# Attention weights of layers two and four brought in during the expert stages ahead, key spreads ahead of the units

## The chip, the cores and the metric

One core of one Trainium2 chip runs the whole kernel as one launch. The metric is the device time of one execution in microseconds, median over executions. TensorE is PE in the profile (PEld its weight loads), VectorE is DVE, ScalarE is ACT, GpSimd is POOL, SyncE is SP. On this kernel SP only waits and issues DMAs, and POOL issues the indirect ones.

## The reference

The tensor `x` has 4 batches of 512 tokens of 256 values. Four layers follow each other, each an attention and a feed-forward part, both on the layer-normalised `x` and both added to it:

```
x = x + attention0(ln(x), ctx)     # 16 heads, 64 keys for each batch, softmax(q.k * tau + delta)
x = x + experts0(ln(x))            # 8 experts, the best 2 of each token, gelu
x = x + attention1(ln(x), ctx)
x = x + experts1(ln(x))            # all 8 routed and 2 shared experts, dense, silu
x = x + local_attention(ctx, ln(x))
x = x + experts2(ln(x))            # 8 experts, best 2, capacity, relu, biases
x = x + attention3(ln(x), ctx)
x = x + experts3(ln(x))            # 8 experts, best 2, capacity, silu gating
```

An attention of layers 0, 1 and 3 has four 256x256 weights (`Wk`, `Wv`, `Wq`, `Wo`) and four biases. Keys and values come from `ctx` (64 rows for each batch) and depend on nothing that the layers before compute; the queries come from `x`. In the text the attentions are called first (layer 0), second (layer 1), third (layer 2, the local one, of another form) and fourth (layer 3). Products are made of FP32 numbers split into a high part (a cast to FP32R on ACT) and a low part (the difference, on DVE), as high by high, high by low and low by high.

## The kernel before

The kernel is a list of stages. A stage is a function for each of the five engines, each engine runs its functions in the order of the list, and the engines meet at semaphores only. The order is: start, attention, router, experts, for each layer, and a last combination and store. An engine may thus be in the next stage while others are in the one before. `x_before` is what a stage is given to wait for: for the second and fourth attention it is that all results of the experts have landed in `ys_scratch` in HBM.

**Attention** (`attention`, line 385). Its opening works on what is the same for all tokens. SP waits for `x_before` (line 440), loads the router's weights, the four weights (443), the key bias (444) and, once POOL has cleared their rows (459), six bias rows (449), and then in layers 1 and 3 the expert results `y_back` (1844). POOL waits for `x_before` and clears three tiles. ACT waits for `x_before` too, casts the context (638), makes the ones (640), clears `vbd` (641), waits for all eleven loads, casts the delta row and the bias rows (644, 645) and the four weights (647). DVE subtracts to get the low parts: context, rows, four weights (function `low`, 723). PE makes the keys (512) as soon as `s_low(4)` says that context, rows, `wk` and `wv` are split, then the values (521, 523). DVE scales the keys (738), ACT casts them (649), DVE splits them.

Then come eight units of 256 tokens, as a pipeline over five engines in which DVE's order is written out (`step`, in `vector`). In layers 1 and 3 DVE first adds the two expert results of each token to `x` (1853, function `add` of `combine`): unit 0 in the first step, units 1 and 2 in the second, 3 to 5 in the third, 6 and 7 in the fourth. A unit goes through statistics (775 to 790), POOL's power (470), normalising on DVE (801), PE's turn (610), ACT's cast to the high part of `xnT` (709), DVE's split (723), the query product on PE (596, 598), ACT's cast (704) and DVE's split of `qT` (723), scores on PE (538, 541), and softmax on DVE, ACT and POOL (750, 752, 673, 758, 760, 492). The scores of a batch need its keys spread into a block layout `kbd`: four operations (500) for a batch. Those of batch 0 are on DVE in the second step, after the second unit's normalising and ahead of the splits of `qT` and `xnT`; those of the others are on POOL, batch 1 in the same step, batches 2 and 3 later.

**Router** (`router`, line 961). In layers 0 and 3 its normalising (`RouterFront`) is done in the attention's last steps; in layer 2 the router stage does it itself, for each unit DVE's statistics and variance (907 to 915), POOL's inverse (920 to 923) and ACT's normalising (928), where DVE's variance of a unit waits for POOL's inverse of the one before. SP stores the normalised tokens in four parts (980). After the logits DVE works through a long chain of small operations that ends in the tables of tokens and experts.

**Experts** (`moe`, line 1279). For 23 tiles of tokens SP loads the expert's weights, POOL gathers the tokens, ACT casts weights (1586, 1597), DVE splits them (1709, 1717), PE multiplies (1475 to 1477). The result is evicted by ACT (1664; in layer 2 by DVE, 1770) and POOL stores it by indirect DMAs (1459) to `ys_scratch`. The stage's first loads and gathers wait for the router's tables.

## Time and profile before

| | us |
|---|---|
| median of 3 runs | 1967.35 (1965.06 to 1968.75) |
| profiled execution, its own time | 1965.02 |
| its span in the profile | 1963.3 |
| PE busy | 1557.6 (79%) |
| DVE busy | 1429.8 (73%) |
| ACT busy | 904.9 (46%) |
| POOL busy | 515.1 (26%) |
| mean granted clock of PE | 0.883 |

Times in the profile are microseconds from the span's start. Roughly, the first attention is at 14 to 187, experts 0 at 217 to 484, the second attention at 484 to 660, the third at 895 to 999, the third router at 999 to 1067, experts 2 at 1067 to 1342, the fourth attention at 1342 to 1515 and the last experts at 1558 to 1940. The granted clock is a share of full speed: 1.0 is 2.4 GHz and 0.5 is 1.2 GHz, the two levels. A merged line of a timeline holds several instructions of one kind, with their whole stretch as its length. A wait's releaser is inferred from semaphores.

### The profile page before, as it was taken

The numbers are of one execution on the slowest core, as the hardware profiler recorded it, in microseconds if no ns is written. First come the engines' busy times: TensorE is split into PE (matmuls) and PEld (weight loads), VectorE is DVE, ScalarE is ACT, GpSimd is POOL, SyncE is SP. The second block draws the span as 40 slices with busy tenths as digits, with TensorE's granted clock in tenths as the row PEclk, the third lists the DMA queues.
The fourth block names the chain that finished last, engine by engine and source line by source line (L and its number), as shares of the span: only waits on it lengthen the run. The fifth ranks groups of instructions, "written<-read, shape, count | busy, mean of one in ns | idle before, by whom it ended". The sixth has DMA issues, their size and how long they took to land.

```text
span 1963.3 us, 32950 instructions
## 1 busy us (share of the span) xinstructions
PE 1557.6 (79%) x10588; PEld 1444.2 (74%) x10588; DVE 1429.8 (73%) x2898; ACT 904.9 (46%) x1765; POOL 515.1 (26%) x676
## 2 busy tenths in 40 slices
PE   2897399997588788885772999994798199999993
PEld 2786399997477677774662899994587189999993
DVE  3884788885788366666426788884885679999985
ACT  2453267664245322222231677672354167777761
POOL 2431144442153100000011344432333122333320
PEclk9997599999699789997855999997899599999997
DMA  2000477773200200000012778763000257667754
GB/s 76 1 23 22 169 235 243 243 232 97 83 1 1 80 22 0 0 0 0 1 44 83 230 238 252 236 206 111 11 12 33 89 194 247 232 228 244 247 187 147
DMA packets 176686, 235.66 MB, mean 120 GB/s; under 512 B 18424, under 2 KB 120972, under 8 KB 176588
## 3 DMA queue, kind: packets, MB, share of 16 engines
q1 hardware_dynamic: 165356, 203.74, 32.5%
q0 software_dynamic: 11232, 30.69, 4.4%
q8 instruction: 52, 0.85, 0.2%
q14 instruction: 46, 0.38, 0.1%
HBM read 210.66 MB, written 23.72 MB: 119 GB/s over the span
## 4 chain that ended last, share of the span: by engine, by line
PE 62%; DVE 18%; ACT 6%; issue 5%; POOL 4%; DMA 3%; SPq 1%; DVEq 0%; POOLq 0%; ACTq 0%
PE psum L1475 12%; PE psum L1477 12%; PE psum L1476 11%; PE psum L572 4%; PE psum L1925 3%; PE psum L1926 3%; PE psum L1927 3%; POOL probs L492 2%; PE psum L955 2%; PE psum L553 2%; DVE x L1853 2%; DVE sums L758 2%; PE psum L2135 2%; PE psum L538 1%; POOL kbd L500 1%
## 5 line engine op out<-in xcount | busy, mean ns | idle before, releaser
L1475 PE MATMUL psum<-xT_parts,w_parts 128*128 128x256 f32 x1024 | 297.6, 291 | 33.3 <-DVE xT_parts L1723 30.7
L1476 PE MATMUL psum<-xT_parts,w_parts 128*128 128x256 f32 x1024 | 294.4, 287 | 0.0
L1477 PE MATMUL psum<-xT_parts,w_parts 128*128 128x256 f32 x1024 | 294.2, 287 | 0.0
L1709 DVE TENSOR_TENSOR w_parts<-arena,w_parts 128x512 fp32r<-128x512 f32 x368 | 237.2, 686 | 66.3 <-ACT w_parts L1586 63.3
L1475 PE MATMUL psum<-w_parts,h_parts 128*128 128x256 f32 x936 | 272.4, 291 | 2.2 <-DVE w_parts L1717 2.2
L1477 PE MATMUL psum<-w_parts,h_parts 128*128 128x256 f32 x936 | 265.4, 284 | 0.0
L1476 PE MATMUL psum<-w_parts,h_parts 128*128 128x256 f32 x936 | 265.2, 283 | 0.0
L1586 ACT CAST w_parts<-arena 128x512 fp32r<-128x512 f32 x368 | 209.7, 623 | 111.1 <-DMA arena<-in_L_ffn_gate_w 37.2
L1475 PEld LDWEIGHTS psum<-xT_parts,w_parts 128*128 128x128 f32 x1024 | 201.2, 197 | 39.4 <-issue 20.6
L1476 PEld LDWEIGHTS psum<-xT_parts,w_parts 128*128 128x128 f32 x1024 | 201.6, 197 | 0.0
L1477 PEld LDWEIGHTS psum<-xT_parts,w_parts 128*128 128x128 f32 x1024 | 201.3, 197 | 0.0
L1717 DVE TENSOR_TENSOR w_parts<-arena,w_parts 128x512 fp32r<-128x512 f32 x276 | 178.0, 684 | 9.5 <-ACT w_parts L1597 9.0
L1475 PEld LDWEIGHTS psum<-w_parts,h_parts 128*128 128x128 f32 x936 | 179.9, 192 | 2.6 <-issue 2.4
L1597 ACT CAST w_parts<-arena 128x512 fp32r<-128x512 f32 x276 | 160.8, 632 | 42.8 <-PE psum L1477 39.2
L1476 PEld LDWEIGHTS psum<-w_parts,h_parts 128*128 128x128 f32 x936 | 180.2, 192 | 0.0
L1477 PEld LDWEIGHTS psum<-w_parts,h_parts 128*128 128x128 f32 x936 | 179.8, 192 | 0.0
L1459 POOL DMA_INDIRECT ys_scratch<-arena,rows_now x117 | 142.2, 1215 | 73.5 <-POOL rows_now L1455 54.3
L1741 DVE TENSOR_TENSOR h_parts<-arena,h_parts 128x512 fp32r<-128x512 f32 x220 | 149.8, 686 | 2.8
L1445 POOL DMA_INDIRECT arena<-xn_scratch,ids_now x117 | 131.4, 1123 | 72.0 <-POOL ids_now L1441 55.6
L492 POOL TENSOR_TENSOR probs<-probs,inverse 128x1024 f32<-128x1024 f32 x48 | 91.3, 1902 | 184.8 <-DVE inverse L760 184.8
L538 PE MATMUL psum<-kbd,qT 128*128 128x512 f32 x288 | 97.6, 451 | 28.1 <-DVE probs L752 14.5
L1455 POOL COPY rows_now<-pair_rows 128x2 int32 (+3 forms) x69 | 25.8, 374 | 338.2 <-ACT arena L1664 235.9
(346 smaller groups left out, 3520.2 us busy)
## 6 DMA issues: line engine op xcount, KB each, us to landing
arena<-in_L_ffn_w SPq DMA_DIRECT2D x92, 512.0 KB, 5.0
arena<-in_L_ffn_W SPq DMA_DIRECT2D x92, 512.0 KB, 5.6
arena<-in_L_ffn_gate_w SPq DMA_DIRECT2D x46, 512.0 KB, 4.6
arena<-in_L_ffn_up_w SPq DMA_DIRECT2D x46, 512.0 KB, 5.8
arena<-in_L_ffn_down_w SPq DMA_DIRECT2D x46, 512.0 KB, 4.8
y_back<-ys_scratch SPq DMA_DIRECT2D x48, 256.0 KB, 3.9
xn_scratch<-xn SPq DMA_DIRECT2D x12, 512.0 KB, 2.9
arena<-in_L_ffn_b SPq DMA_DIRECT2D x23, 128.0 KB, 3.3
```

The lines of the kernel that those rows point to most:

```text
L492: g.tensor_tensor(p, p, inverse[n].unsqueeze(2).to_broadcast([P, HEADS, KEYS]), ALU.mult)\
L538: t.matmul(bank(c), qT[k % 2][za][:, c, n * P:(n + 1) * P], kbd[zb][:, c, bass.ds(b, 1), :].rearrange("p a n -> p (a n)"), start=(za, zb) ...
L1445: g.indirect_dma_start(out=x_rows[:, s.u, n, :], out_offset=None, in_=xn_rows, in_offset=bass.IndirectOffsetOnAxis(ap=ids_now[:, s.u, n:n ...
L1459: g.indirect_dma_start(out=ys, out_offset=bass.IndirectOffsetOnAxis(ap=rows_now[:, s.u, n:n + 1], axis=0), in_=y_rows[:, s.u, n, :], in_of ...
L1475: t_eng.matmul(o, ah, bh, start=first, stop=False)
L1476: t_eng.matmul(o, ah, bl, start=False, stop=False)
L1477: return t_eng.matmul(o, al, bh, start=False, stop=last)
L1586: a.copy(in_parts[m][s.u][0].rearrange("p c f -> p (c f)")[:, quarter(q)], raw_in[m][s.u][:, quarter(q)])\
L1597: a.copy(out_parts[s.u * lead][0].rearrange("p c o -> p (c o)")[:, q * 512:(q + 1) * 512], raw_out[s.u][:, q * 512:(q + 1) * 512]).then_in ...
L1709: ins = v.tensor_tensor(lo, raw_in[m][s.u][:, quarter(q)], hi.bitcast(FP32), ALU.subtract)
L1717: ins = v.tensor_tensor(lo, raw_out[s.u][:, part], hi.bitcast(FP32), ALU.subtract)
L1741: v.tensor_tensor(h_cols(s, 1, p), of, h_cols(s, 0, p).bitcast(FP32), ALU.subtract).then_inc(s_hsplit.sem, 1)
```

## The change

- A new class `AttentionWeights` holds the loads, casts and splits of an attention's weights. For layers 1 and 3 its parts are called from the stages ahead: `clear` (bias rows, on POOL) and `load` (eleven DMAs, on SP) in the routers of layers 0 and 2, `high` (four casts on ACT) and `low` (four splits on DVE) at the start of the expert stages of layers 0 and 2. In layer 0 they are called in the attention's opening as before.
- Buffers are laid out anew in the shared memory, so that raw weights, bias rows and split weights lie where the expert stages of layers 0 and 2 keep nothing.
- In the second and fourth attention ACT's and POOL's opening waits for the last expert products (`expert_products`) instead of `x_before`; POOL waits for `x_before` after its two memsets.
- In all three attentions DVE's four key spreads of batch 0 move from the second step to the place right after the split of the keys, ahead of the first unit.
- The third attention's three norm semaphores now share those of the other attentions.

```diff
+        class AttentionWeights:
+            def __init__(self, L):
+                self.L = L
+                self.s_cleared = signal("attn_rows_cleared", 1)
+                self.s_w = signal("attn_weights", 11 * 16)
+                self.s_high, self.s_low = signal("attn_weights_high", 4), signal("attn_weights_split", 4)
+            def clear(self, g):
+                g.memset(rows_raw[:, :], 0.0).then_inc(self.s_cleared.sem, 1)
+            def load(self, sp):
+                for n, k in enumerate("kvqo"):
+                    sp.dma_start(w_raw[n], io[f"L{self.L}_xcond_W{k}"].rearrange("(c p) o -> p c o", p=P)).then_inc(self.s_w.sem, 16)
...
+                sp.wait_ge(*self.s_cleared(1))
+                for at in (0, 32):
+                    for n, k in enumerate("qvo"):
+                        sp.dma_start(rows_raw[at:at + 1, n * D:(n + 1) * D],
+                                     io[f"L{self.L}_xcond_b{k}"].rearrange("(o d) -> o d", o=1)).then_inc(self.s_w.sem, 16)
+            def high(self, a):
+                a.wait_ge(*self.s_w(11 * 16))
+                for n in range(4):
+                    a.copy(wp[n][0], w_raw[n]).then_inc(self.s_high.sem, 1)
+            def low(self, v):
+                for n in range(4):
+                    v.wait_ge(*self.s_high(n + 1))
+                    v.tensor_tensor(wp[n][1], w_raw[n], wp[n][0].bitcast(FP32), ALU.subtract).then_inc(self.s_low.sem, 1)
...
             def gpsimd(g):
+                if mixture:
+                    wait_all(g, expert_products)
+                else:
+                    weights.clear(g)
+                g.memset(zero_one[:, 0, :], 0.0).then_inc(s_clear.sem, 1)
+                g.memset(zero_one[:, 1, :], 1.0).then_inc(s_clear.sem, 1)
                 if x_before is not None:
                     wait_all(g, x_before)
-                g.memset(rows_raw[:, :], 0.0).then_inc(s_rows0.sem, 1)
-                g.memset(zero_one[:, 0, :], 0.0).then_inc(s_clear.sem, 1)
-                g.memset(zero_one[:, 1, :], 1.0).then_inc(s_clear.sem, 1)
...
             def tensor(t_eng):
                 t.wait_ge(*s_clear(3))
-                t.wait_ge(*s_low(4))
+                t.wait_ge(*s_low(2))
+                t.wait_ge(*weights.s_low(2))
...
             def scalar(a):
-                if x_before is not None:
-                    wait_all(a, x_before)
+                if mixture:
+                    wait_all(a, expert_products)
                 a.copy(ctxp[0], ctxT[:, :, :, :, :]).then_inc(s_high.sem, 1)
...
-                a.wait_ge(*s_w(11 * 16))
+                a.wait_ge(*weights.s_w(11 * 16))
...
-                for n in range(4):
-                    a.copy(wp[n][0], w_raw[n]).then_inc(s_high.sem, 1)
+                if not mixture:
+                    weights.high(a)
...
                 low(kt_low, kt, kt_high).then_inc(s_low.sem, 1)
-                v.wait_ge(*s_low(7))
+                v.wait_ge(*s_low(3))
+                for z in range(2):
+                    for c in range(DC):
+                        spread_keys(v, z, c, 0).then_inc(s_kbd.sem, 1)
...
-                    if first(i) and k == 1:
-                        v.wait_ge(*s_low(7))
-                        for z in range(2):
-                            for c in range(DC):
-                                spread_keys(v, z, c, 0).then_inc(s_kbd.sem, 1)
...
@@ router, sync @@
                     for i in range(B):
                         sp.wait_ge(*front.s_norm(TPB * i + TPB))
+                        if i == 0 and next_weights:
+                            next_weights.load(sp)
                         sp.dma_start(xn_rows.rearrange("(t p) d -> p t d", p=P)[:, TPB * i:TPB * i + TPB, :],
@@ router, gpsimd @@
                     for u in range(UNITS):
                         front.inverse(g, u)
+                        if u == 0:
+                            next_weights.clear(g)
+                elif next_weights:
+                    next_weights.clear(g)
@@ moe @@
+            products_done["last"] = [s_mm2[u](half[u]) for u in range(2)]
...
+                if next_weights:
+                    next_weights.high(a)
...
+                if next_weights:
+                    next_weights.low(v)
```

## Rows read from the trace of the kernel before

**Rows 1.** The page, chain that ended last, shares by engine:
```profile
PE 62%; DVE 18%; ACT 6%; issue 5%; POOL 4%; DMA 3%; SPq 1%; DVEq 0%; POOLq 0%; ACTq 0%
```

**Rows 2.** Chain of waits, second attention's joint (start us, us, what):
```profile
493.96 0.69 DVE wk L723
494.65 0.61 DVE wv L723
...
495.40 2.92 PE psum L512 x12
...
500.63 0.89 DVE x L1853 x2
...
515.28 4.10 DVE kbd L500 x4
519.38 0.60 DVE qT L723
```

**Rows 3.** Timeline of that joint (start us, us, engine, line, operation, [idle before <-releaser]):
```profile
481.39 0.97 POOL L1459 DMA_INDIRECT ys_scratch<-arena,rows_now  x1 [0.30 <-issue]
...
485.43 1.04 ACT L641 COPY vbd<-zero_one 128x1024 f32<-128x1024 f32 x1
...
491.47 0.41 ACT L644 CAST rows<-delta_q 128x256 fp32r<-128x256 f32 x1 [5.00 <-DMA rows_raw<-in_L_xcond_bo]
...
505.34 1.04 PE L610 MATMUL psum<-ident,xnb 128*128 128x128 f32 x4 [3.49 <-DVE xnb L801]
...
516.49 0.58 ACT L709 CAST xnT<-psum 128x512 fp32r<-128x512 f32 x1 [4.71 <-PE psum L610]
```

**Rows 4.** Timeline, fourth attention's joint:
```profile
1339.23 0.97 POOL L1459 DMA_INDIRECT ys_scratch<-arena,rows_now  x1 [0.30 <-issue]
...
1357.31 1.79 DVE L1853 SCALAR_TENSOR_TENSOR x<-y_back,best,x 128x256 f32<-128x256 f32 x4
...
1373.11 0.58 ACT L709 CAST xnT<-psum 128x512 fp32r<-128x512 f32 x1 [4.71 <-PE psum L610]
```

**Rows 5.** Instructions of line 500 on DVE (ns min/median/max):
```profile
L500 DVE TENSOR_TENSOR kbd<-kt_high,head_of x6: 1524/1524/1525, 40.4 to 1373.3; 128x512 fp32r<-128x512 f32 x6
L500 DVE TENSOR_TENSOR kbd<-kt_low,head_of x6: 676/677/679, 43.3 to 1375.3; 128x512 fp32r<-128x512 f32 x6
```

**Rows 6.** Instructions of tile y_back, its loads:
```profile
DMA to landing us min/median/max: 2.7/3.9/6.2
```

**Rows 7.** Timeline, first attention:
```profile
34.37 0.66 PE L610 MATMUL psum<-ident,xnb 128*128 128x128 f32 x4 [1.05 <-DVE xnb L801]
...
45.27 1.65 PE L538 MATMUL psum<-kbd,qT 128*128 128x512 f32 x3 [4.04 <-DVE qT L723]
...
54.29 1.90 POOL L492 TENSOR_TENSOR probs<-probs,inverse 128x1024 f32<-128x1024 f32 x1 [6.56 <-DVE inverse L760]
55.32 1.23 DVE L752 TENSOR_TENSOR probs<-psum,top 128x1024 f32<-128x1024 f32 x1
...
60.11 1.08 DVE L790 TENSOR_SCALAR var_eps<-moments 128x2 f32<-128x2 f32 x1
```

**Rows 8.** Timeline, starts of the expert stages of layers one and three:
```profile
222.13 1.14 ACT L1586 CAST w_parts<-arena 128x512 fp32r<-128x512 f32 x2 [33.85 <-DMA arena<-in_L_ffn_w]
...
1071.49 1.29 DVE L1709 TENSOR_TENSOR w_parts<-arena,w_parts 128x512 fp32r<-128x512 f32 x2 [4.46 <-ACT w_parts L1586]
```

**Rows 9.** Timeline, third router:
```profile
1001.69 0.17 DVE L915 TENSOR_SCALAR token_rows<-token_rows 128x2 f32<-128x2 f32 x1
...
1001.95 0.21 POOL L920 TENSOR_SCALAR token_rows<-token_rows 128x2 f32<-128x2 f32 x1 [0.67 <-DVE token_rows L915]
```

**Rows 10.** Windows (stretch, us, busy of PE, PEld, DVE, ACT, POOL, PEclk, DMA, GB/s):
```profile
521.00:660.00 139.00, 119.19 (x679) 104.15 (x678) 105.18 (x208) 61.28 (x121) 49.99 (x51) 0.93 0.02 5
```

More of the change, by code:

```diff
@@ L204, in build @@
             vbd = vbd_t[:, :]
-            wp = [both(f"w{k}", DC, D) for k in "kvqo"]
-            ctxp = both("ctx_parts", DC, B, 2, KEYS)
+            total_t, inverse_t, top_t = (at_sb(k, [P, 2, HEADS]) for k in ("sums", "inverse", "top"))
+            total, inverse, top = ([z[:, n, :] for n in range(2)] for z in (total_t, inverse_t, top_t))
+            pad("rows_raw", ROWS_RAW_AT - 9216 - 96)
+            rows_raw = at_sb("rows_raw", [P, 3 * D])
+            zero_one = at_sb("zero_one", [P, 2, 256])
+            qT = [both(f"qT{k}", DC, 2 * P) for k in range(2)]
+            pad("w_raw", W_RAW_AT - ROWS_RAW_AT - 768 - 512 - 2048)
+            w_raw_t = at_sb("w_raw", [P, 4, DC, D])
+            w_raw = [w_raw_t[:, n] for n in range(4)]
             pT_t = [at_sb(f"probsT{k}", [P, PAIRS, 2 * P]) for k in range(2)]
             pT = [t[:, :, :] for t in pT_t]
-            qT = [both(f"qT{k}", DC, 2 * P) for k in range(2)]
             xnT, hT = (both(k, DC, 2 * P) for k in ("xnT", "headsT"))
@@ L216, in build @@
             ones_full = at_sb("ones_full", [P, 2 * P], FP32R)
-            rows_raw = at_sb("rows_raw", [P, 3 * D])
-            w_raw_t = at_sb("w_raw", [P, 4, DC, D])
-            w_raw = [w_raw_t[:, n] for n in range(4)]
-            zero_one = at_sb("zero_one", [P, 2, 256])
+            ctxp = both("ctx_parts", DC, B, 2, KEYS)
             kt_t, kt_low_t = at_sb("kt", [P, DC, B * KEYS]), at_sb("kt_low", [P, DC, B * KEYS])
@@ L223, in build @@
             kt, kt_low, kt_high = kt_t[:, :, :], kt_low_t[:, :, :], kt_high_t[:, :, :]
-            probs_t, top_t = at_sb("probs", [P, 2, HEADS * KEYS]), at_sb("top", [P, 2, HEADS])
-            probs, top = ([z[:, n, :] for n in range(2)] for z in (probs_t, top_t))
+            probs_t = at_sb("probs", [P, 2, HEADS * KEYS])
+            probs = [probs_t[:, n, :] for n in range(2)]
             xnb_t = at_sb("xnb", [P, 2, 2, D])
             xnb = [xnb_t[:, n] for n in range(2)]
-            total_t, inverse_t = at_sb("sums", [P, 2, HEADS]), at_sb("inverse", [P, 2, HEADS])
-            total, inverse = ([z[:, n, :] for n in range(2)] for z in (total_t, inverse_t))
+            token_rows = at_sb("token_rows", [P, 64])
+            pad("w", ARENA + W_SPLIT_AT - 30528)
+            wp = [both(f"w{k}", DC, D) for k in "kvqo"]
             y_back_t = at_sb("y_back", [P, 16, D])
@@ L387, in attention @@
+        products_done = {}
+        def attention(L, front, weights, x_before, x_here=None, mixture=None):
             load, add, s_comb = mixture or (None, None, None)
+            expert_products = products_done["last"] if mixture else None
             LINKS = 4 + 2 + 4
-            io_w = {k: io[f"L{L}_xcond_W{k}"] for k in "kvqo"}
-            s_w = signal("attn_weights", 11 * 16)
-            s_rows0 = signal("attn_rows_cleared", 1)
-            s_high = signal("attn_high_parts", 6 + 2)
@@ L588, in step @@
                         if first(i) and k == 1:
-                            t.wait_ge(*s_low(6))
+                            t.wait_ge(*weights.s_low(4))
                         t.wait_ge(*s_xT(u + 1))
@@ L730, in vector @@
                 low(rows[32:33, D:4 * D], rows_raw[32:33, :], rows[32:33, D:4 * D]).then_inc(s_low.sem, 1)
-                for n in range(4):
-                    v.wait_ge(*s_high(n + 3))
-                    low(wp[n][1], w_raw[n], wp[n][0]).then_inc(s_low.sem, 1)
+                if not mixture:
+                    weights.low(v)
                 if x_here is not None:
@@ L959, in logits, with router @@
                 ins.then_inc(self.s_lg_ps.sem, 1)
-        def router(L, front, x_before):
+        def router(L, front, x_before, next_weights=None):
             nonlocal s_xn_out
@@ L2263, in layer_experts @@
         def layer_experts(L):
[L2264 removed]
+            return {0: lambda: moe(0, "gelu", io["L0_ffn_w1"], io["L0_ffn_w2"], routed=x_done, next_weights=weights),
                     1: lambda: dense_experts([io[f"L1_ffn_routed_{k}"] for k in ("w1", "w3", "w2")],
@@ L2279, in build @@
             else:
-                parts = [lambda: attention(L, front, x_done, s_x_in(16) if L == 0 else None, combine() if L else None)]
+                here = weights if L else AttentionWeights(0)
+                parts = [lambda: attention(L, front, here, x_done, s_x_in(16) if L == 0 else None, combine() if L else None)]
+            weights = AttentionWeights(L + 1) if L in (0, 2) else None
             if 2 * L + 1 < stages:
-                parts += [lambda: router(L, front, x_done), layer_experts(L)]
+                parts += [lambda: router(L, front, x_done, weights), layer_experts(L)]
             for make in parts:
```

41 lines of the change are left out of this document (18 added, 23 removed).

## The prediction

> **What bounds the kernel now.** The page's chain of waits comes first: PE is 62% of it, DVE 18%, ACT 6% [rows 1]. The reader is to see that no engine bounds the whole: the expert stages hang on PE, the attentions on a chain that goes round DVE, ACT, POOL and PE. The change touches the joints between stages, so the next view is the chain at the joint ahead of the second attention: two weight splits (0.69 and 0.61), 2.92 us of key products, and only at 500.63 does DVE add the first expert outputs to x [rows 2]. The third view, the timeline of that joint, shows what stands ahead of these. POOL issues the last store at 481.39, free at 482.36; then all wait for its landing, SP issues eleven weight and bias loads, and ACT casts the rows only at 491.47, after 5.00 us idle for the last bias [rows 3]. So these 19 us are a latency chain in which nearly nothing needs the stored rows. The fourth attention has the same joint [rows 4].
>
> **Joint of the second attention.** Eleven loads, four casts and four splits leave it, and the rest of the opening (context parts, zeros and ones, rows) now waits for the last expert product, not for the store to land. POOL comes last, as both its store issues stay ahead: free at 482.36, first memset at 482.40, second by 482.71 (0.31 each). From the second memset to the clearing of values on ACT it was 0.66 (484.77 to 485.43), so that starts at 483.37, takes 1.04, and the rows' cast starts at 484.43 instead of 491.47 [rows 3]. The context's cast and split start at ACT's last eviction and are shorter than that. From the rows' cast to the first add it was 9.16 us (491.47 to 500.63). Out of this go the two weight splits ahead of the key products, 1.33 us with a gap of 0.03 [rows 2]; into it come DVE's four key spreads. Without POOL beside it one took 0.68, at a pitch of 0.64 [rows 5]: 2.56, and 2.60 with the wait ahead. 9.16 - 1.33 + 2.60 = 10.43, and the first add starts at 494.86: **5.8 us** earlier.
>
> Is y_back there by then? Its loads stood behind the eleven; now they start where the first of those stood, at 484.65 [rows 3], the second half 0.5 later, at some 485.2. From issue to landing took 2.7 to 6.2 us, 3.9 in the middle [rows 6], so it is there by 491.4 at the latest: 3.5 us to spare.
>
> **The spreads' old place.** In the second attention they were 4.10 us of the chain [rows 2], but not all comes back. With them gone DVE ends the second unit's normalising at 515.28 (old times), splits qT at once, and then waits: PE's turn and ACT's cast of xnT end at 516.49 + 0.58 = 517.07 [rows 3], the split takes 0.68, and the next adds start at 517.75. They started at 515.28 + 4.10 + 0.60 + 0.60 = 520.58 [rows 2]: **2.8 us**. The new bound is PE's turn and ACT's cast. POOL's own spreads run beside this before and after alike. No row shows qT's split beside them. DVE's spread there took 1.52 against 0.68 [rows 5]; such a delay on both splits would cost 1.7 us and leave 1.1. The row nearest in form is DVE's subtraction that reads PSUM as the splits do: 1.23 us for 1024 elements with POOL's multiplication beside it, just twice a split's 0.6 [rows 7]. I take 2.8; the ends are 1.1 and 4.1.
>
> **Fourth attention.** POOL ends at 1339.23 + 0.97 = 1340.20, the rows' cast starts 2.07 later (as 482.36 to 484.43) at 1342.27, and the first add 10.43 on, at 1352.70 instead of 1357.31: **4.6 us**, less than at the second since SP's loads took less there. The spreads' old place lay as in the second: ACT's cast of xnT stands 15.80 us behind the first add (1373.11), there 15.86 (516.49), so I take **2.8 us** again [rows 3, 4].
>
> The key products took 0.24 each at both joints [rows 2], PE at its lower level after a pause of some 17 us. The pause is now some 8.6 us (478.4 to 487). The turn at 505.34 was slow after 3.49 us already, 1.04 for four against 0.66 at 34.37 [rows 3, 7]. So I leave them slow. At the higher level (twelve at half the time) they would give 1.4 us more at each joint.
>
> **First attention.** Nothing is loaded earlier, but the spreads move ahead of the first unit, which with all behind it comes 2.6 us later. The second normalising ended at 40.52 (scores at 45.27, less 0.04, qT's split 0.61 and the spreads' 4.10) [rows 7]. Now PE's scores wait for that plus the second turn. With PE as quick as before this is 40.52 + 2.6 + 0.04 + 0.66, scores at 43.85: 1.4 us gained. But PE's pause ahead of the first turn grows from 1.05 to 3.6 us, which at the second attention made turns take 1.04. Then each of the two turns has 0.4 more, scores are at 44.65, and **0.6 us** is gained, which I take; the ends are 1.4 and, with both splits held up, -0.5.
> The Trainium skill ("TensorE: Matmul & The Clock Gate", Part 1: The HAM clock gate) has an idle array fall back to the lower of its two levels, which speaks against this part of the change: by it 0.6 us, and by the quick turn of the old order 1.4. The slow turn after 3.49 us agrees with it.
>
> **What the expert stages pay.** SP: the eleven loads are issued in the router stage ahead of SP's four stores of xn, and in the first router SP also waits for POOL to clear the bias rows, after POOL's last inverse. The last store waited for a tile that needs this inverse anyway, so it is late by the memset's 0.74, some issues and at most three stores, under 12 us. The gathers need it only once the router is through: ACT was idle 33.85 us by then, since 188.3 [rows 8]. Nothing, and 12 us spare for more than that. ACT's four casts: it has those 33.85 us; nothing. DVE's four splits, 2.7 us, stand between the router's last operation and the first expert split; there DVE waits for expert weights, 4.46 us in the third layer (the shorter of the two) [rows 8]. Nothing; were that cover gone, 2.7 us in either layer.
> Third router: POOL's memset (0.74) falls between the first and second inverse, in a loop DVE-POOL-DVE of 1.83 us that is on the chain. POOL was idle 0.67 us there, up to 1001.95; the memset would end at about 1002.04, 0.1 us too late. DVE's tensor_scalar at 1001.69 [rows 9] falls beside it, and a like one took 1.08 instead of 0.17 beside POOL's multiplication [rows 7]. If it is held to 1002.04, POOL starts at 1002.04 + 0.17 + 0.08: **0.3 us** lost, which I take; 0.1 is the other end.
> The Trainium skill ("SBUF — State Buffer", Who interferes with whom) says that a tensor_scalar in a two-port mode and a GpSimd operation keep each other out for a whole instruction. It speaks against the change: by it 0.3, without it 0.1. No row here shows it for a memset.
>
> **Sum.** 5.8 + 2.8 + 4.6 + 2.8 + 0.6 - 0.3 = 16.3 us. The profiled execution took 1965.0 us (span 1963.3), so one like it takes 1948.7. It is 2.3 under the median of the runs shown, 1967.35; that comes to **1951.0 us**, 0.8% less. No later stage starts at a fixed time; all that follows moves along.
>
> **Rivals.** Splits held by POOL: 1.7 us less in each mixing attention and nothing gained in the first, 12.3 in all, 1955.0. For it the spread at 1.52, against it the PSUM row [rows 5, 7].
> No cover at the expert starts: 2.7 us twice, 1956.4. For it: 2.7 go into 4.46. Against it: the first cast there waits for a DMA.
> y_back late: if its rows came only when DVE could start before, the joints would give nothing, and 2.8 + 2.8 + 0.6 - 0.3 = 5.9 stays, 1961.4. It would need 15 us from issue; 6.2 was the longest [rows 6].
> The other side: PE's clock stays low into the units, as new pauses stand ahead of them. Over the second attention's units PE was busy 119 us at a granted clock of 0.93 [rows 10], 15 us a unit; a unit at half the clock costs up to 15 more. From about 1.1 units on it eats the gain; three would make it 1996. For it: the clock was low at every joint. Against it: 0.93 was granted there after longer pauses.
>
> **Chances.** Forecast 0.71, held splits 0.11, no cover 0.07, y_back late 0.05, low clock 0.04, and 0.02 that nothing moves. The forecast's ends are 22.7 us (spreads 4.1 twice, key products 1.4 twice, first attention 1.4, memset 0.1) and 11.8: 1944.6 and 1955.5. With the no-cover case and 2 us by which medians wander the range is 1944.5 to 1957.5. A difference under 0.2% (3.9 us) can't be told from none. Faster 0.71 + 0.11 + 0.07 + 0.05, less 0.01 for what may come together, 0.93; same 0.03; slower 0.04.
>
> **What would show it.** In the new profile the first add of the second attention comes some 13.5 us after POOL's last store issue instead of 19.2; DVE is idle ahead of it for rows and key products alone; the four spreads stand ahead of it at 0.64 each; between the second normalising and the next adds DVE waits 1.2 us for ACT's xnT; the casts and splits of attention weights stand ahead of the first expert ones. I am wrong if DVE waits for y_back at the first add, if qT's split takes over 1 us, if the first expert split starts later after its cast than before, or if the units' granted clock is under 0.9.

## The result and the profile after

The changed kernel takes 1949.83 us (median of 4 runs, 1947.65 to 1954.41) against 1966.74 us (1965.06 to 1968.75) for the kernel before: a ratio of 0.9919, 95% interval [0.9906, 0.9932]. 1951.0 was predicted, with 1944.5 to 1957.5 as range. The profiled execution took 1949.94 us, with a span of 1948.2.

Timeline of the changed kernel at the second attention's joint (start us, us, engine, line, operation, [idle before <-releaser]); it answers to [rows 2, 3]:
```profile
476.59 0.59 ACT L1701 COPY arena<-psum 128x512 f32<-128x512 f32 x1 [5.17 <-PE psum L1514]
...
478.15 1.22 DVE L756 TENSOR_TENSOR ctx_parts<-ctxT,ctx_parts 128x1024 fp32r<-128x1024 f32 x1 [9.64 <-ACT ctx_parts L671]
478.29 1.93 POOL L1496 DMA_INDIRECT ys_scratch<-arena,rows_now  x1 [0.79 <-POOL rows_now L1492]
480.52 0.97 POOL L1496 DMA_INDIRECT ys_scratch<-arena,rows_now  x1 [0.30 <-issue]
...
482.42 1.04 ACT L674 COPY vbd<-zero_one 128x1024 f32<-128x1024 f32 x1
483.36 0.40 ACT L677 CAST rows<-delta_q 128x256 fp32r<-128x256 f32 x1
...
485.91 2.90 PE L545 MATMUL psum<-ctx_parts,wk 128*128 128x256 f32 x12 [9.36 <-issue]
...
491.14 1.29 DVE L532 TENSOR_TENSOR kbd<-kt_high,head_of 128x512 fp32r<-128x512 f32 x2
492.35 1.29 DVE L532 TENSOR_TENSOR kbd<-kt_low,head_of 128x512 fp32r<-128x512 f32 x2
493.55 1.79 DVE L1894 SCALAR_TENSOR_TENSOR x<-y_back,best,x 128x256 f32<-128x256 f32 x4
```
The rows' cast on ACT follows the clearing of values without a pause, where it had been idle 5.00 us for a bias [rows 3]. The four spreads stand ahead of the first add. One thing was not foreseen: of POOL's last two store issues, which took 0.97 each in the kernel before, the first now takes 1.93, beside DVE's context split of 1.22.

Three rows of the kernel before at this joint that the prediction draws on and [rows 3] does not hold (484.65 is where the first of the eleven loads is issued, 484.77 the memset from which the 0.66 is counted), with the last eviction:
```profile
478.42 0.58 ACT L1664 COPY arena<-psum 128x512 f32<-128x512 f32 x1 [5.17 <-PE psum L1477]
...
484.65 0.39 SPq L443 DMA_DIRECT2D w_raw<-in_L_xcond_Wk  x1
484.77 0.31 POOL L461 MEMSET zero_one<- 128x256 f32 x1
```

Changed kernel, the third adds of that attention, where the spreads had stood:
```profile
508.29 0.68 DVE L756 TENSOR_TENSOR qT<-psum,qT 128x512 fp32r<-128x512 f32 x1
...
509.57 0.59 ACT L742 CAST xnT<-psum 128x512 fp32r<-128x512 f32 x1 [4.71 <-PE psum L643]
...
510.19 0.69 DVE L756 TENSOR_TENSOR xnT<-psum,xnT 128x512 fp32r<-128x512 f32 x1 [1.23 <-ACT xnT L742]
510.80 3.50 DVE L1894 SCALAR_TENSOR_TENSOR x<-y_back,best,x 128x256 f32<-128x256 f32 x8
```
qT's split takes 0.68 beside POOL's spreads, so it isn't held, and DVE waits 1.23 us for ACT's xnT.

**Where the time went, stretch by stretch.** The next table cuts each profile at nine points that a row shows: PE's first key product, the end of each router (the last operation on `ids`), PE's last expert product, and DVE's first add of expert outputs to x. Each figure is the difference of two start times in us. The second and third profiles of the kernel before and a second one of the changed kernel come from the runs below.

| stretch | before | again | third | changed | again | predicted gain | first pair's gain |
|---|---|---|---|---|---|---|---|
| start to first key product | 26.18 | 25.52 | 25.21 | 26.30 | 25.88 | 0 | -0.1 |
| first attention, first router | 190.82 | 189.86 | 190.96 | 187.43 | 187.14 | 0.6 | 3.4 |
| first expert stage | 261.10 | 261.03 | 261.11 | 262.55 | 263.18 | 0 | -1.5 |
| last product to first add, second attention | 22.53 | 21.56 | 21.85 | 17.28 | 17.28 | 5.8 | 5.3 |
| first add to third router's end | 565.08 | 565.76 | 567.38 | 563.22 | 563.09 | 2.5 | 1.9 |
| third layer's expert stage | 270.13 | 270.23 | 270.85 | 269.73 | 269.73 | 0 | 0.4 |
| last product to first add, fourth attention | 21.47 | 21.66 | 21.65 | 16.80 | 16.80 | 4.6 | 4.7 |
| first add to fourth router's end | 198.01 | 198.73 | 198.13 | 195.77 | 195.78 | 2.8 | 2.2 |
| fourth layer's expert stage | 379.28 | 379.57 | 380.32 | 380.23 | 380.11 | 0 | -1.0 |
| to the end | 28.66 | 28.61 | 28.11 | 28.88 | 28.39 | 0 | -0.2 |

16.3 us were predicted, and 15.1 came (1963.3 to 1948.2). The total hides misses of opposite sign: the first attention brought 2.8 us more than forecast, while the first expert stage took 1.5 us and the fourth 1.0 that had been put at nothing, the second attention's joint gave 0.5 less, and the two stretches behind the joints gave 0.6 less each. That 1951.0 came so near to 1949.83 is in part luck.

### The profile page after: what moved, and what is told of

Its sections match the earlier page's. It is cut to its first block, busy times and chain, and to the rows that moved or that the text cites. A ratio compares the mean times of both kernels' runs of the same rounds, so it can differ in the third digit from the quotient of the medians.

```text
span 1948.2 us, 32950 instructions
## 1 busy us (share of the span) xinstructions
PE 1556.2 (80%) x10588; PEld 1443.0 (74%) x10588; DVE 1424.7 (73%) x2898; ACT 904.7 (46%) x1765; POOL 520.0 (27%) x676
## 4 chain that ended last, share of the span: by engine, by line
PE 62%; DVE 18%; ACT 6%; issue 5%; POOL 5%; DMA 3%; SPq 1%; DVEq 0%; POOLq 0%; ACTq 0%
PE psum L1512 12%; PE psum L1514 12%; PE psum L1513 12%; PE psum L605 4%; PE psum L1966 3%; PE psum L1967 3%; PE psum L1968 3%; POOL probs L524 2%; PE psum L985 2%; PE psum L586 2%; DVE x L1894 2%; DVE sums L793 2%; PE psum L2176 2%; PE psum L571 1%; POOL kbd L532 1%
```

## The experiments

The first four kernels ran on one chip, the next four on another, the last three on a third, each group beside the kernel before (1967.25, 1965.82, 1970.62 us).

### The weights alone
```diff
 # DVE, first unit of an attention: spreads back in their old place
-                for z in range(2): for c in range(DC): spread_keys(v, z, c, 0)  # ahead of the units
+                    if first(i) and k == 1: ... spread_keys(v, z, c, 0)         # in the second step
```


> The changed kernel with DVE's four key spreads of batch 0 back in the second step, in all three attentions; the weights still come in ahead. Theory (the joints are a chain, the two parts add): without the spreads ahead of it the first add of the second attention starts 2.6 us sooner after POOL's last store issue, 10.4 instead of 13.0 us, and the third group of adds comes 2.8 us later relative to the first; the first attention falls back to its old timing, 2.8 us. Total about 13.5 us faster than the kernel before, 3.3 slower than the changed one: ratio 0.993. Rival 1 (the spreads fill a wait for y_back): the first add does not start sooner, DVE waits there for y_back's landing, and the gain is 2.6 us less at each joint, about 8 us. Rival 2 (most of the gain comes from the spreads): under 6 us faster than before.

1954.5 us, ratio 0.9933 [0.9912, 0.9954], which is 12.8 us under the kernel before. From the last product to the first add it takes 14.86 and 14.37 us, 7.7 and 7.1 less than before: the joints gain that much, and the changed kernel spends 2.4 of it on the spreads that now stand in them. The first attention takes 190.56, as before. And this is the kernel that settles the rival of a late y_back:
```profile
480.56 1.93 POOL L1498 DMA_INDIRECT ys_scratch<-arena,rows_now  x1 [0.79 <-POOL rows_now L1494]
482.80 0.97 POOL L1498 DMA_INDIRECT ys_scratch<-arena,rows_now  x1 [0.30 <-issue]
...
493.41 1.80 DVE L1896 SCALAR_TENSOR_TENSOR x<-y_back,best,x 128x256 f32<-128x256 f32 x4
```
The first add stands 10.61 us behind the last store issue, against 13.03 in the changed kernel. In the latter y_back had been there for over 2 us when it was needed.

### The spreads alone
```diff
 # kernel before, DVE
+                for z in range(2): for c in range(DC): spread_keys(v, z, c, 0)
```


> The kernel before with only the four key spreads moved ahead of the first unit. Theory: at the second and fourth attention 2.6 us are paid ahead of the first add and 2.8 come back at the old place, so +0.2 each; at the first attention the trace of the changed kernel had a lead of 1.4 us at the first scores and 2.8 after some units, as PE's clock was high for those scores. Total 3 to 4 us faster than before, ratio 0.998. Rival 1 (PE falls to its low level ahead of the first turn in the first attention, as the prediction had it): 0.6 there, 1 us in all, not to be told from none. Rival 2 (the spreads' full 4.1 us come back): 4.1 - 2.6 at each, over 4.5 us in all.

1963.43 us, ratio 0.9985 [0.9975, 0.9995], 3.8 us under the kernel before by the medians and 3.0 by the ratio; with the 12.8 of the weights the medians give 16.6, and both together brought 16.9. In the second attention the first add comes 24.37 us behind the last product (22.53 before), and the rest up to the router's end is 2.2 shorter; in the fourth it is 24.10 (21.47 before) and 2.6 shorter. So within a mixing attention the move is worth 0.4 us and nothing: the gain behind the joint is paid in the joint. Its worth lies in the first attention, 187.29 us instead of 190.82.

### Opening gated on the landed store again
```diff
-                    wait_all(g, expert_products)      # POOL; the same for ACT
+                    wait_all(g, x_before)
```


> The changed kernel, in which ACT's and POOL's opening waits again for the stored expert results instead of the last products. Theory: the rows' cast then starts 2.4 us after the landing instead of 0.4, so the first add is 2.0 us later after the landing; but POOL's store issue isn't slowed by the context split beside it (1.93 and 1.34 back to 0.97), which gives 1.0 and 0.4 back. Net 1.0 to 1.6 us slower at each of two joints, 2.6 in all against the changed kernel, still 14 faster than before: ratio 0.993. Rival (the gate is what made the gain): over 4 us lost at each joint, ratio 0.996 or more. Rival 2 (the slow store issue is nothing of the context split): POOL's two issues stay at 1.93 and 1.34.

1952.31 us, ratio 0.9932 [0.9909, 0.9956]. The joints take 18.14 and 18.24 us, 0.86 and 1.44 more than in the changed kernel, and both store issues are at 0.97 again, since DVE's split has moved away from them:
```profile
478.12 0.97 POOL L1496 DMA_INDIRECT ys_scratch<-arena,rows_now  x1 [0.79 <-POOL rows_now L1492]
479.39 0.97 POOL L1496 DMA_INDIRECT ys_scratch<-arena,rows_now  x1 [0.30 <-issue]
```
So of the 5.3 us that the joint gained, 4.4 are the eleven loads, casts and splits, less the spreads, and 0.9 the earlier gate. The gate is worth more by itself: from the last store issue to the first add it takes 14.85 us here and 13.03 in the changed kernel, 1.8 less, and the slower issue takes half of that back.

### DVE's context split behind POOL's stores
```diff
+                v.wait_ge(*s_clear(2))                # DVE, ahead of the context's split
```


> The changed kernel, in which DVE's context split waits for POOL's second memset, so that it runs behind POOL's last store issues. Theory (DVE's split with two SBUF inputs holds up POOL's descriptor writing): the first of the last two store issues falls from 1.93 to 0.97 us at the second attention and from 1.34 to 0.97 at the fourth, the memsets and with them the first add come 1.0 and 0.4 us earlier, 1.3 us in all faster than the changed kernel. Rival (a slow issue is chance, as issues of 1.2 us are common in the expert stage): the issue times don't follow the split, no change beyond 0.3 us at either joint.

1951.93 us, ratio 0.9925 [0.9905, 0.9946]. Timeline at the second attention's joint:
```profile
477.38 0.97 POOL L1497 DMA_INDIRECT ys_scratch<-arena,rows_now  x1 [0.79 <-POOL rows_now L1493]
478.66 0.97 POOL L1497 DMA_INDIRECT ys_scratch<-arena,rows_now  x1 [0.31 <-issue]
...
480.24 1.22 DVE L756 TENSOR_TENSOR ctx_parts<-ctxT,ctx_parts 128x1024 fp32r<-128x1024 f32 x1 [12.63 <-POOL zero_one L491]
```
Nothing but the split's place was changed, and the issue is back from 1.93 to 0.97; the joint takes 16.32 instead of 17.28. So the slow issue cost 0.96 us there, and without it the joint would have given 6.2. At the fourth attention the issue had taken 1.34 and the joint falls from 16.80 to 16.42. The median is no lower for it: in this kernel's profile the stretch from the second attention's first add to the third router's end took 1.2 us more than in the changed one (564.37), that behind the fourth's first add 1.8 (197.61), and the fourth expert stage 1.8 (382.00); more on these below.

The Trainium skill ("SBUF — State Buffer", Who interferes with whom) says that a DVE instruction with two inputs in SBUF contends with a GpSimd instruction that reads SBUF; it infers that descriptor generation is left alone by such a `tensor_tensor`, as that needs the write side. The second part and this measurement differ, 0.97 us without the split beside it and 1.93 with it, and the measurement decides.

### Zeros and ones set during the router
```diff
 # POOL, opening
-                g.memset(zero_one[:, 0, :], 0.0).then_inc(s_clear.sem, 1)
-                g.memset(zero_one[:, 1, :], 1.0).then_inc(s_clear.sem, 1)
 # POOL, router stage ahead
+                if next_weights:
+                    next_weights.constants(g)
```


> The zeros and ones that ACT's clearing of values waits for are set by POOL in the router stage ahead of the second and fourth attention, no longer behind its last store issue. Everything else is the changed kernel. Theory (the POOL-ACT chain of the opening sets the first add): in the changed kernel the rows' cast stood at 483.36, some 3.9 us behind ACT's clearing path from POOL's last memset; without it ACT clears values as soon as its own evictions are through (about 478.5), the rows' cast comes at about 479.5 to 480, and the first add 3 to 3.9 us earlier at each joint, about 6 to 7.8 us for both: 1942 to 1944 us. Rival A (y_back becomes the bound): y_back was issued at 483.81, and with 2.7 to 6.2 us to landing it is there at 486.5 to 490, so the first add is held to that only with the slow landings; then 3 us at most in all the rest. Rival B (two memsets in the routers cost as much as they save, since the routers' loop is itself on the chain): 0.6 us lost in each router, and at most 5 us gained. Rival C (the gain is given back in the expert stages, whose starts varied by 1 to 4 us between executions): first add earlier, the time the same within 2 us.

1947.57 us, ratio 0.9907 [0.9892, 0.9922]; the changed kernel had 1948.68 on the same chip. Timeline at the same joint:
```profile
478.00 0.59 ACT L1708 COPY arena<-psum 128x512 f32<-128x512 f32 x1 [5.17 <-PE psum L1521]
...
480.68 0.40 ACT L682 CAST rows<-delta_q 128x256 fp32r<-128x256 f32 x1
...
481.94 1.17 POOL L1503 DMA_INDIRECT ys_scratch<-arena,rows_now  x1 [0.30 <-issue]
...
490.87 1.79 DVE L1901 SCALAR_TENSOR_TENSOR x<-y_back,best,x 128x256 f32<-128x256 f32 x4
```
From the last eviction to the rows' cast it takes 2.68 us instead of 6.77, and from the last product to the first add 13.19 and 12.71 instead of 17.28 and 16.80: 4.09 at both joints, where the theory had 3 to 3.9. The time misses the 1942 to 1944 us that were to follow from it. So POOL's two store issues and two memsets bounded the joint of the changed kernel. DVE still isn't idle ahead of the add; y_back does not bound here either.

Of these 8.2 us the span kept 2.9 and the median 1.1. The profile says where the rest of the span's went: first attention and router 189.07 instead of 187.43 (1.6), second attention to third router 564.12 instead of 563.22 (0.9), fourth attention to fourth router 197.55 instead of 195.77 (1.8), fourth expert stage 382.14 instead of 380.23 (1.9), while the other stretches give 1.0 back together. Beside the first two the profile shows a lower clock of PE, 0.73 instead of 0.98 over ten microseconds of the first units, and 0.92 instead of 0.96 over 50 us of the second attention. The windows of this kernel (stretch, us, busy of PE, PEld, DVE, ACT, POOL, PEclk, DMA, GB/s):
```profile
42.00:52.00 10.00, 8.60 (x37) 7.23 (x38) 7.25 (x14) 2.63 (x4) 3.20 (x4) 0.73 0.00 0
599.00:649.00 50.00, 45.71 (x267) 41.30 (x266) 26.54 (x55) 21.73 (x43) 13.81 (x17) 0.92 0.00 1
```
and of the changed kernel:
```profile
42.00:52.00 10.00, 7.45 (x41) 5.73 (x39) 8.64 (x17) 3.29 (x5) 4.30 (x5) 0.98 0.00 0
601.00:651.00 50.00, 45.70 (x276) 41.26 (x275) 27.45 (x57) 22.64 (x44) 13.83 (x17) 0.96 0.00 1
```
4% of 50 us are 2, more than the 0.9 that were lost there. Taken over 50 us that begin 107.5 us behind the first add, the clock is 0.93 in the kernels with joints of 16.32 and 13.19 us (the latter also in the combined kernel below), and 0.95 to 0.98 in the other ten profiles. The weights alone, with a joint of 14.86 us, are among these ten (0.95), so an earlier first add does not by itself bring the lower clock on; what does stays open. What the fourth attention and the fourth expert stage lost stays open: over the 40 us from the latter's first products the clock was 0.87 here, but also in a profile of the kernel before whose stage took 379.57.

### Weight splits behind the first expert splits
```diff
 # DVE, start of an expert stage
-                if next_weights:
-                    next_weights.low(v)
 ...
+                    if k == 0 and next_weights:
+                        next_weights.low(v)
```


> DVE's four splits of attention weights are moved from between the router's last operation and the first expert split to behind the first expert splits. Everything else is the changed kernel. Theory (the splits beside POOL's copy of ids_now and its first gather issue slow these, 0.18 to 0.71 us and about 0.97 to 1.33 us, and so delay the first expert rows): ids_now's copy is back at about 0.2 us, the gather's issue at about 1 us, the first turn of the expert stage comes 0.8 to 1.4 us earlier in layers one and three, and the time is 1.5 to 3 us less, about 1947 to 1948. Rival (DMA landings set the start of the expert stage, and vary from execution to execution): POOL's operations are short again, but the lead that the expert stages give back stays between 0 and 4 us without a pattern, and the time is the same within 2 us.

1949.48 us, ratio 0.9916 [0.9903, 0.993]: no difference to the changed kernel, where 1.5 to 3 us had been expected. The rows are clear all the same. Start of the first expert stage in the changed kernel:
```profile
213.72 0.18 DVE L1244 TENSOR_SCALAR ids<-arena 128x39 int32<-128x39 f32 x1
213.94 0.69 DVE L420 TENSOR_TENSOR wk<-w_raw,wk 128x512 fp32r<-128x512 f32 x1
213.97 0.71 POOL L1478 COPY ids_now<-ids 128x2 int32<-128x2 int32 x1 [37.56 <-DVE ids L1244]
...
217.24 0.95 POOL L1482 DMA_INDIRECT arena<-xn_scratch,ids_now  x1 [0.30 <-issue]
...
219.42 2.62 DVE L1748 TENSOR_TENSOR w_parts<-arena,w_parts 128x512 fp32r<-128x512 f32 x4 [2.99 <-ACT w_parts L1623]
...
224.99 1.11 PE L1522 MATMUL psum<-ident,arena 128*128 128x128 f32 x4 [14.05 <-DMA arena<-xn_scratch,ids_now]
```
and with the splits later:
```profile
213.89 0.18 DVE L1244 TENSOR_SCALAR ids<-arena 128x39 int32<-128x39 f32 x1
214.14 0.18 POOL L1478 COPY ids_now<-ids 128x2 int32<-128x2 int32 x1 [37.59 <-DVE ids L1244]
...
216.79 0.95 POOL L1482 DMA_INDIRECT arena<-xn_scratch,ids_now  x1 [0.30 <-issue]
...
222.75 1.12 PE L1522 MATMUL psum<-ident,arena 128*128 128x128 f32 x4 [11.64 <-DMA arena<-xn_scratch,ids_now]
```
DVE's own work is not late: its first expert split stands 5.7 us behind `ids` with the four splits ahead of it and 5.9 without. POOL is: its copy of the row numbers takes 0.71 instead of 0.18, the second gather is issued 3.52 instead of 2.90 us behind `ids`, and its rows then need 7.8 us to PE's first turn instead of 6.0. Over all thirteen profiles the first turn comes 10.3 to 11.3 us behind `ids` in the six with the splits there, and 8.8 to 9.0 in the seven without; in the third layer 10.4 to 10.8 against 7.9 to 8.8. These two groups don't touch. The first gather is slower as well with the splits there (1.33 instead of 1.23 us in the first layer, 1.50 instead of 1.10 in the third).

What comes of it at the stage's end is less. First expert stage: 262.4 to 263.2 with the splits, 261.5 and 261.7 with the splits later, 261.0 to 261.1 in the kernel before, 260.1 with the spreads alone: about 1.1 us lost by the splits' place. In the third layer the late turn is made up within the stage: 269.6 to 269.8 in five of the six (271.80 in the weights alone), 270.1 to 270.9 in six of the seven without (266.74 once). One gains 1.1 and the other loses 0.5, and the sum of these the time cannot show.

### The three together, y_back's first load ahead of the router's
```diff
 # SP, opening of the second and fourth attention
-                front.load(sp)                        # ahead of y_back
+                        if u == 0:
+                            front.load(sp)            # behind y_back's first loads
```


> Zeros and ones set early as in the one kernel of this group, splits behind the first expert splits as in the other, and besides y_back's first loads issued ahead of the next router's weight loads on SP, some 0.8 us earlier. Theory: the three add up, the first add of the second attention is then set by POOL's last store issue plus DMA, or by the rows' cast at about 480: 7 to 10 us less than the changed kernel, 1940 to 1943 us. Rival (y_back bounds the joint): the first add has DVE idle for y_back and stands at about 487 to 489; then 4 to 8 us less, and this kernel is 1 to 2 us under the one with the constants alone.

1943.96 us (1942.03 to 1944.47), ratio 0.9886 [0.9871, 0.9901]; the changed kernel had 1948.34 to 1949.13 in the same runs. It beats both kernels, by 4.7 us the changed one, where 7 to 10 had been expected. The joints take 13.19 and 12.71 us as with the early constants, to the hundredth, so the earlier y_back is worth nothing; the first expert stage takes 261.45. What it kept over the kernel with the constants alone is mostly the fourth attention (196.31 instead of 197.55), the fourth expert stage (380.76 instead of 382.14), the first (261.45 instead of 262.75) and the end (27.29 instead of 28.14); only the first expert stage has a cause in the code.

### The changed kernel and the kernel before once more


> The changed kernel once more, not edited. Theory (the starts of the expert stages hang on when their DMAs land, which differs between executions): first add of both mixing attentions, routers and attention units within 0.3 us of the profile after relative to the stage's own start, but the lead over the kernel before shifts by 1 to 4 us in at least one expert stage; the time is again 1948 to 1952 us. Rival (the give-back in the first and third expert stage is caused by the change): it repeats with the same 1.4 us in the first expert stage, within 0.3 us.

1948.68 us, ratio 0.9911 [0.9896, 0.9926]. The joints are the same to the hundredth (17.28, 16.80), and so nearly is the first expert stage's late turn (11.22 against 11.27 us); that stage takes 263.18, 0.6 more than the first time. The give-back there is the change's, not chance. My theory of wandering DMA landings had wanted a shift of 1 to 4 us in some expert stage, and the largest is this 0.6; the rival is nearer, though by its own bound of 0.3 us it missed too.

> The kernel before, not edited, profiled again. In the fourth expert stage, whose code the change does not touch, the last product stood 379.28 us behind ids in the profile of before, and 379.1 to 382.5 in the eight kernels with the change in whole or in part; the difference arises in the first 50 us, where PE's granted clock was 1.00 from the third group on in before and 0.73 to 0.83 after. Theory (whether PE falls to its lower level at the pauses there is chance): this second profile of before lies anywhere between 379 and 382.5, and may show a clock of 0.7 to 0.9 in that stretch. Rival (something in the changed kernel brings it about): 379.1 to 379.5 again, clock 1.00.

> The kernel before, not edited, a third profile, for the same question: by chance 379 to 382.5 us from ids to the last product of the fourth expert stage, by a cause in the change 379.1 to 379.5 again. In the first expert stage, by the theory that DVE's four weight splits hold the gathers: 8.5 to 9.0 us from ids to the first turn in every profile without the splits there (8.77 in before), 10.3 to 11.3 with them.

1964.29 and 1967.32 us. The fourth expert stage takes 379.57 and 380.32 us. Windows of ten microseconds in it that begin some 33 us behind `ids`, of the first profile of the kernel before, then the second, then the third:
```profile
1588.00:1598.00 10.00, 9.19 (x76) 9.19 (x77) 7.21 (x13) 6.02 (x12) 1.17 (x2) 1.00 0.27 80
```
```profile
1587.00:1597.00 10.00, 8.86 (x61) 8.86 (x62) 6.06 (x10) 5.26 (x11) 1.50 (x2) 0.83 0.24 80
```
```profile
1590.00:1600.00 10.00, 9.57 (x69) 9.58 (x70) 5.97 (x11) 5.38 (x11) 0.95 (x1) 0.84 0.29 80
```
So the low clock there comes without the change as well, and the profiles of the kernel before that have it take 0.3 and 1.0 us more. The rival (379.1 to 379.5, clock 1.00) falls. The values of 382.0 to 382.5 stand only in kernels with the weights moved (three of eight), and three profiles of the kernel before do not exclude that the change makes them likelier.

> Spreads alone, not edited since, profiled again. First turn of the first expert stage 8.5 to 9.0 us behind ids as in the first profile (8.94). First attention: the turn ahead of the first unit was slow in the first profile (1.12 after a pause of 4.10 us) and quick in the changed kernel (0.66 after 3.13). If the level is set by the length of the pause, slow again with about 4.1; if by chance, either. Lead over before at the router 2.5 to 3.5 us.

1957.79 us in its one run. The first turn of the first expert stage stands 9.03 us behind `ids`. PE in the first attention, this profile:
```profile
35.92 0.66 PE L610 MATMUL psum<-ident,xnb 128*128 128x128 f32 x4 [3.47 <-DVE xnb L804]
42.12 1.12 PE L610 MATMUL psum<-ident,xnb 128*128 128x128 f32 x4 [0.77 <-DVE xnb L804]
42.89 1.63 PE L538 MATMUL psum<-kbd,qT 128*128 128x512 f32 x3
```
and the first profile of the same kernel:
```profile
36.83 1.12 PE L610 MATMUL psum<-ident,xnb 128*128 128x128 f32 x4 [4.10 <-DVE xnb L804]
43.49 0.66 PE L610 MATMUL psum<-ident,xnb 128*128 128x128 f32 x4 [0.77 <-DVE xnb L804]
44.12 0.96 PE L538 MATMUL psum<-kbd,qT 128*128 128x512 f32 x3
```
One program, two orders of PE's levels: once the first turn is quick and the second with the scores slow, once the other way round. With the quick scores the first attention and router take 187.29 us, with the slow ones 188.81. This run is also 5.6 us under the first one's median; 3.3 of that lie in the third layer's expert stage (266.74 against 270.08), and no run shows why.

## Why the prediction came out as it did

**Joint of the second attention, 5.8 predicted, 5.3 measured.** The mechanism stood: POOL's chain bounds, y_back is in time. The failed step is "free at 482.36", POOL's two store issues at 0.97 each. The context's split had been called shorter than POOL's chain and so free. It runs beside the first of those issues and doubles it, and moving it away gave 0.96 back. Counted from the last eviction's row, the last issue came 0.96 late, the rows' cast 0.76, and the first add 0.52, as the stretch from cast to add took 10.19 instead of 10.43; in it the four spreads took 2.41 (491.14 to 493.55) instead of 2.60.

**Fourth attention, 4.6 predicted, 4.7 measured.** There too the issue was slower (1.34), yet with the smaller cost of 0.4.

**The spreads' old place, 2.8 twice.** The third adds of the second attention came 2.6 us earlier still than its first add. ACT's xnT was the new bound (1.23 idle predicted as 1.2), and qT's split was not held by POOL's spreads. The spread at 1.52 had spoken for a delay [rows 5]; the subtraction from PSUM, the row against it [rows 7], was the better guide. By the end of the router 1.9 and 2.2 were left; the kernel before differs by 2.3 us between its own profiles over the first of these two stretches.

**First attention, 0.6 predicted, 3.4 measured: the largest miss.** The failed step is the clock. From the slow turn at 505.34 [rows 3] the prediction took it that PE would be at its lower level for both turns after a pause of some 3.6 us. Changed kernel:
```profile
37.02 0.66 PE L643 MATMUL psum<-ident,xnb 128*128 128x128 f32 x4 [3.13 <-DVE xnb L836]
39.13 1.62 PE L629 MATMUL psum<-xnT,wq 128*128 128x256 f32 x6 [1.45 <-issue]
...
43.22 0.66 PE L643 MATMUL psum<-ident,xnb 128*128 128x128 f32 x4 [0.77 <-DVE xnb L836]
43.86 0.97 PE L571 MATMUL psum<-kbd,qT 128*128 128x512 f32 x3
```
The first turn is still quick, PE falls only for the query products (1.62 where 0.95 stood before), and is up again for the second turn and the scores. From the first key product to the first scores it takes 17.56 us instead of 19.09: 1.5 gained, the upper end of the prediction's 1.4. The working ended at these scores, and this is its second failed step, as 1.9 of the 3.4 came behind them. In the kernel before the scores had come after 4.04 us of idle PE at the lower level, 1.65 us for three [rows 7]; the granted clock over 43 to 53 us was 0.58. In the changed kernel the three take 0.97. The spreads' new place thus takes a pause out from in front of the scores and puts it ahead of the first turn and the query products. Slow query products cost nothing here: in the second profile of the kernel before they were slow too (1.60), and its scores stood the same 19.09 us behind the first key product. Nine profiles have the spreads moved. In six of them first attention and router take 187.1 to 187.7 us, 3.2 less than the mean of 190.55 of the four without the move. In two the second turn and the scores were slow, 189.07 and 188.81: so with these at the lower level the move is still worth some 1.5, what it gains up to the first scores, not 0.6. The ninth, the combined kernel, took 189.29 with quick scores. Its first turn was slow after 5.09 us of pause, but a slow first turn after 4.10 stands in one of the six as well; DVE's scaling of the keys began 4.03 us behind the first key product instead of 3.15, after a wait for a DMA, and the rest is open. The Trainium skill ("TensorE: Matmul & The Clock Gate", Part 1: The HAM clock gate) has an idle array fall to the lower level. The 1.62 behind two pauses (3.13 and 1.45 us) agrees with it; the prediction had put the price of it in the wrong place.

**Third router, -0.3 predicted, -0.1 measured.**
```profile
992.13 0.74 POOL L399 MEMSET rows_raw<- 128x768 f32 x1
...
992.61 0.28 DVE L945 TENSOR_SCALAR token_rows<-token_rows 128x2 f32<-128x2 f32 x1
...
992.98 0.22 POOL L950 TENSOR_SCALAR token_rows<-token_rows 128x2 f32<-128x2 f32 x1
```
DVE's operation beside the memset took 0.28 instead of 0.17 and ended at 992.89, with the memset's end at 992.87. It was stretched to about that end, not started behind it with its full 0.17, which the 0.3 had assumed. POOL's next operation stands 0.37 us behind its start, 0.26 in the kernel before [rows 9]: 0.1 lost, the prediction's other end.

**Expert stages, nothing predicted.** For SP and ACT that held. For DVE the cover was there, and its first expert split is not late; but "nothing" asked only whether DVE had the time, not who works beside it. The failed step is "Nothing" for them. Its splits slow POOL's copy and gathers, 1.5 us in the first layer and nothing left over in the third; about 1.1 came back with the splits moved. The rival without cover had the right place with the wrong mechanism: 2.7 us of DVE's queue, where what was lost went through POOL.

**The rivals.** The units ran at 0.93 over 139 us as before [rows 10], so PE's clock did not stay low. Where it differed at the first scores the stretch differed by 1.5 us (187.29, 188.81), not by a unit's 15.

## What to carry to other kernels

When work is moved into the idle time of one engine, look at who issues beside it: DVE operations with two operands in SBUF made POOL's indirect DMA issues up to twice and its small copies four times as long here. Put them behind such an issue, not beside it, and then look at the whole time: 0.96 us at a joint and 2 us at a stage's first turn came back in these runs, and neither median came out under the changed kernel's. When a wait moves, follow it to what PE does behind it: the pause in front of the scores was on the chain, and the slow query products were not. In a latency chain, list what each instruction really needs: two memsets of constants that had their place behind the last store by habit were worth 4.09 us at each of two joints, though of these 8.2 the time kept 1.1.

## What the runs showed of the hardware

An indirect DMA's issue on POOL took 0.97 us alone, 1.93 beside a DVE split of 128x1024 (1.22), 1.34 where it began 0.7 us behind that split's start, and 1.17 beside the small splits of the rows. A gather whose issue stood beside splits also had its rows later after it (7.8 us from the second issue to PE's turn instead of 6.0); why the landing is late as well stays open.

The level of PE's clock at a place is not the same from one execution to the next: a turn after 3.13, 3.47 or 3.59 us of pause was quick, one after 3.49 [rows 3], 4.10 or 5.09 slow, and one after only 0.77 us either. Stretches of one unchanged program differed between its profiles, by up to 2.3 us in the kernel before (189.86 to 190.96, 565.08 to 567.38, 379.28 to 380.32), as much as some of the terms summed here. How much of that is the clock's level is not shown.
